# Score and plain products of different heads in one round, longer products in halves, one bank for small products

## The chip, the cores and the metric

The kernel runs on one core of one Trainium2 chip. The metric is the device time of one execution in microseconds (us), and the time of a kernel is the median of its runs. Three runs of the kernel before took 552.23, 553.81 and 554.02 us.

## The reference

The kernel computes one transformer block in fp32 on a batch of 8 sequences with 512 tokens of 128 channels: layer norm, attention with 16 heads of 8 channels, a residual, a second layer norm, and a mixture of 8 experts with the two best experts per token and a capacity of 512 tokens each.

```
x = layernorm(x)                       # 8 x 512 x 128
xw    = einsum('bhtd,hde->bhte', x_h, w_att_val)
att   = softmax(einsum('bhte,bhse->bhts', xw, x_h) / sqrt(8))
o     = einsum('bhts,bhsd->bhtd', att, x @ wv_w.T + wv_b)
x     = x + o @ out_w.T + out_b
logits = relu(xn @ rw1 + rb1) @ rw2 + rb2        # xn = layernorm(x)
vals, ids = top_k(logits, 2); probs = softmax(vals)
pos   = cumsum(one_hot(ids)) - 1                 # place within the expert, dropped from 512 on
eo[e] = relu(disp[e] @ ew1[e] + eb1[e]) @ ew2[e] + eb2[e]
out   = x + sum over the two experts of eo[ids, pos] * probs
```

## The kernel before

Work is laid out in groups G of four heads, four groups to a batch, 32 groups in all, and each group has eight slots j. One loop over G and j, the same on every engine, is the order in which each engine takes its work; nothing is scheduled by a planner, and engines meet by semaphores alone. The loop runs over eight groups more in front and eight behind, for work that runs ahead of attention or follows it.

A slot has on TensorE:

- two **scores** (`score`, L451), transposed score products of two heads of a pair. Keys and queries are split into bf16 parts and stacked on 64 rows for each head, so head 0 of a pair lies in rows 0 to 63 and head 1 in rows 64 to 127 of the same tile. ScalarE takes the exponential of each (L642) and writes `probs`.
- two **plain** products (`plain`, L462), queries against keys without the transposition, again one for each head of a pair, for a group that comes one or two later. VectorE reduces each to its row maxima (L927); GpSimd and two transposing DMAs bring them into the queries before the scores of that group begin.
- in odd slots the **values** product (`values`, L476): four heads, each on a column tile of 32, accumulated in one bank (`acc`) that is read out every second group. An fp32 matmul stands in the trace as two matmuls, so a values product is eight.
- in nearly every even slot one **small** product (`small`, L482 to L541): the transposes avT, oT, zT and yT, the q/v projection (qv), the output projection (out), the router's four products hid, logT and logit, and the running count of the routing (rank). The table `SMALL` says in which slot each stands, which engine reads it, and for which batch it is. In a full batch of 32 slots 15 of 16 even slots have one.

The order of a slot on TensorE is score of head 0, plain of head 0, score of head 1, plain of head 1, longer product.

PSUM has eight banks of 512 fp32 columns. Bank 3 is `acc`. Banks 0 to 2 are a ring for all that ScalarE reads: scores and small products alike, in the order of the loop (`act_bank`). Banks 4 to 7 are a ring of four for all that VectorE reads: plain products, avT, out, logit and the last two rank (`dve_bank`). A product waits until the one that used its bank last has been read:

```
need(pe, act_read, act_turn("exp", G, 2 * j + i) - ACT_BANKS)
need(pe, dve_read, dve_turn("plain", X, 2 * u + i) - DVE_BANKS)
```

After the loop come the router of the last batches, and eight experts one after the other (L568 transposes, L577 first layer, L591 second layer), each fed by DMA.

Of the kernel before, what the change touches and what calls it, by code (L numbers as in the profile page):

```python
# [27 lines left out]
P = 128  # L28
# [21 lines left out]
ACT_BANKS, BANK_ACC, DVE_BANKS = 3, 3, 4  # L50
# [23 lines left out]
def live(i, n):  # L74

    return 0 <= i < n
# [48 lines left out]
def turns():  # L125

    act, dve = {}, {}
    for G in range(FIRST, LAST):
        for j in range(SLOTS):
# [13 lines left out]
ACT_TURN, DVE_TURN = turns()  # L143


# [5 lines left out]
def dve_turn(name, i, part=0):  # L151
    return DVE_TURN[name, i, part] + 1 if i >= 0 else 0

# [6 lines left out]
def build(nc, x, w_att, wv_w, wv_b, out_w, out_b, rw1, rb1, rw2, rb2, ew1, eb1, ew2, eb2, out):  # L160
# [7 lines left out]
    with ExitStack() as ctx:  # L168
# [116 lines left out]

        act_full, act_read = sem("act_full"), sem("act_read")
        dve_full, dve_read = sem("dve_full"), sem("dve_read")
# [135 lines left out]
        def _(pe):  # L423
# [20 lines left out]
            def score(G, j, i):  # L444

                st, pair = j // 2, j % 2
                if j == 0 and i == 0:
                    pe.wait_ge(*landed(mT_in, G))
                need(pe, act_read, act_turn("exp", G, 2 * j + i) - ACT_BANKS)
# [4 lines left out]
            def plain(X, u, i):  # L454

                pair, tt = u // TT, u % TT
                if u == 0 and i == 0:
                    pe.wait_ge(*landed(kT_in, X))
                    pe.wait_ge(*landed(qT_in, X))
                need(pe, dve_read, dve_turn("plain", X, 2 * u + i) - DVE_BANKS)  # L460
                head = slice(STACK * i, STACK * i + STACK)
                pe.matmul(dve_bank("plain", X, 2 * u + i), qs[X % 2][head, pair, tt * P:(tt + 1) * P],  # L462
                          ks[X % 4][head, pair, :], start=True, stop=True).then_inc(dve_full, 1)

            def values(G, st):
# [3 lines left out]
                if st == 0:  # L469
                    if n == 0:  # L470
                        need(pe, av_out, G // 2)
                    pe.wait_ge(act_read, act_turn("qv", G // GB, 1))
# [7 lines left out]
            def token_transposes(bank, tile):  # L480
                for tt in range(TT):
# [3 lines left out]
            def small(name, reader, i, part):  # L485
                if reader == "act":
                    need(pe, act_read, act_turn(name, i, part) - ACT_BANKS)
                    bank = act_bank(name, i, part)
                else:
                    need(pe, dve_read, dve_turn(name, i, part) - DVE_BANKS)  # L490
                    bank = dve_bank(name, i, part)
                if name == "avT":
                    pe.wait_ge(av_out, i + 1)
                    mm = token_transposes(bank, lambda tt: av[:, tt * P:(tt + 1) * P])
                elif name == "oT":
                    pe.wait_ge(dve_read, dve_turn("avT", GB // 2 * i + GB // 2 - 1))
                    mm = token_transposes(bank, lambda tt: o_tok[:, tt, :, :].rearrange("p h d -> p (h d)"))
                elif name == "zT":
                    for tt in range(TT):
                        pe.wait_ge(z_done, TT * i + tt + 1)  # L500
                        mm = pe.transpose(bank[:, tt * P:(tt + 1) * P], z[i % 2][:, tt, :], ident[:, :])  # L501
                elif name == "yT":
                    for tt in range(TT):
                        pe.wait_ge(y_norm, TT * i + tt + 1)
                        mm = pe.transpose(bank[:, tt * P:(tt + 1) * P], rec[i % RECS][:, tt, 0, 0:C], ident[:, :])
                elif name == "qv":
                    pe.wait_ge(act_read, act_turn("zT", i))
                    for n in range(2):
                        tt = 2 * part + n
                        mm = pe.matmul(bank[:, n * 2 * C:(n + 1) * 2 * C], zT[:, tt * P:(tt + 1) * P],  # L510
                                       w_qv[:, :, :].rearrange("p a c -> p (a c)"), start=True, stop=True)
                elif name == "out":
                    pe.wait_ge(act_read, act_turn("oT", i))
                    for tt in range(TT):
# [816 lines left out]
```

## Time and profile before

| | before |
|---|---|
| median of 3 runs | 553.81 us |
| the profiled execution | 554.34 us |
| its span, first to last instruction | 552.6 us |
| mean granted TensorE clock | 0.928 |
| TensorE busy (matmul) | 483.2 us, 87% |
| VectorE busy | 422.3 us, 76% |
| ScalarE busy | 342.4 us, 62% |
| GpSimd busy | 331.6 us, 60% |

Busy times and shares are of the span. Matmuls overlap in the trace, and a line's busy time counts overlapping time once. The main loop over the 32 groups lies between some 39 us (first score) and 424 us; the router of the last batches follows, the experts lie between 463 and 525 us, and the last DMAs and sums close the span. All rows below are from the profiled execution.

### The profile page before, as it was taken

The numbers are of one execution on the slowest core, as the hardware profiler recorded it, in microseconds if no ns is written. First come the engines' busy times: TensorE is split into PE (matmuls) and PEld (weight loads), VectorE is DVE, ScalarE is ACT, GpSimd is POOL, SyncE is SP. The second block draws the span as 40 slices with busy tenths as digits, with TensorE's granted clock in tenths as the row PEclk, the third lists the DMA queues.
The fourth block names the chain that finished last, engine by engine and source line by source line (L and its number), as shares of the span: only waits on it lengthen the run. The fifth ranks groups of instructions, "written<-read, shape, count | busy, mean of one in ns | idle before, by whom it ended". The sixth has DMA issues, their size and how long they took to land.

```text
span 552.6 us, 9668 instructions
## 1 busy us (share of the span) xinstructions
PE 483.2 (87%) x2975; PEld 171.2 (31%) x2975; DVE 422.3 (76%) x997; ACT 342.4 (62%) x666; POOL 331.6 (60%) x761
## 2 busy tenths in 40 slices
PE   3599999999999999999999999999998624999920
PEld 2132223222322332232233223223222312677720
DVE  6899899988998999899989989998941430344453
ACT  2028877888888888878787887887796111222100
POOL 5965444545385658858885885787375574254540
PEclk9559999999999999999999999999999575999975
DMA  7346656456554454362533444264110002245258
GB/s 207 59 76 120 107 140 115 95 117 116 124 102 99 105 103 96 72 90 43 96 62 58 67 77 83 37 104 59 19 25 3 5 4 59 84 122 145 63 187 301
DMA packets 127915, 50.39 MB, mean 91 GB/s; under 512 B 105850, under 2 KB 120012, under 8 KB 127864
## 3 DMA queue, kind: packets, MB, share of 16 engines
q1 hardware_dynamic: 123064, 44.82, 38.9%
q0 software_dynamic: 3072, 2.52, 1.6%
q10 hardware_dynamic: 1728, 2.43, 1.2%
q8 instruction: 24, 0.39, 0.3%
q14 instruction: 27, 0.22, 0.1%
HBM read 13.64 MB, written 14.78 MB: 51 GB/s over the span
## 4 chain that ended last, share of the span: by engine, by line
PE 75%; DMA 6%; DVE 5%; POOL 4%; issue 4%; ACT 3%; SPq 2%; POOLq 0%; ACTq 0%; DVEq 0%
PE ps L476 20%; PE ps L451 16%; PE ps L462 11%; PE ps L577 6%; PE ps L591 5%; PE ps L520 5%; PE ps L510 3%; ACT probs L642 3%; PE ps L482 2%; POOL dispatched_rows L1251 2%; DVE neg_max L927 2%; PE ps L515 2%; DMA qm<-qa 1%; DMA probs<-expert_rows 1%; PE ps L524 1%
## 5 line engine op out<-in xcount | busy, mean ns | idle before, releaser
L927 DVE TENSOR_REDUCE neg_max<-ps 128x1 f32<-128x512 f32 x512 | 322.6, 681 | 30.3 <-PE ps L462 28.7
L642 ACT ACTIVATE probs<-ps 128x512 f32<-128x512 f32 x512 | 275.1, 600 | 57.9 <-PE ps L451 57.5
L476 PE MATMUL ps<-probs,va 128*25 128x512 f32 x1024 | 135.6, 602 | 0.1
L462 PE MATMUL ps<-ks,qs 64*128 64x512 bf16 x512 | 128.9, 390 | 0.6 <-DVE neg_max L927 0.5
L451 PE MATMUL ps<-qm,ks 64*128 64x512 bf16 x512 | 124.8, 387 | 4.5 <-ACT probs L642 1.7
L451 PEld LDWEIGHTS ps<-qm,ks 64*128 64x128 bf16 x512 | 32.2, 92 | 176.7 <-ACT probs L642 143.9
L1251 POOL DMA_INDIRECT dispatched_rows<-rec,slot x56 | 56.0, 1000 | 17.5 <-issue 15.7
L1132 POOL TENSOR_SCALAR qa<-neg_max 128x16 bf16<-128x16 f32 x32 | 8.4, 263 | 82.0 <-DVE neg_max L927 81.9
L1295 POOL DMA_INDIRECT expert_rows<-q,meta x32 | 31.3, 979 | 37.2 <-DVE q L995 31.4
L462 PEld LDWEIGHTS ps<-ks,qs 64*128 64x128 bf16 x512 | 35.7, 96 | 20.9 <-DVE neg_max L927 13.3
L520 PE MATMUL ps<-yT,rw_s 128*128 128x512 f32 x64 | 37.8, 683 | 0.8 <-ACT yT L676 0.8
L476 PEld LDWEIGHTS ps<-probs,va 128*25 128x25 f32 x1024 | 18.6, 102 | 49.3 <-issue 25.2
L577 PE MATMUL ps<-xT,w 128*128 128x512 f32 x64 | 31.6, 637 | 1.5 <-ACT xT L700 0.8
L591 PEld LDWEIGHTS ps<-w,hT 128*128 128x128 f32 x256 | 29.8, 192 | 5.1 <-issue 5.1
L591 PE MATMUL ps<-w,hT 128*128 128x128 f32 x256 | 29.9, 275 | 0.9 <-DVE hT L981 0.9
L676 ACT ACTIVATE hid<-ps,b_hid 128x512 f32<-128x512 f32 x32 | 22.0, 689 | 8.6 <-PE ps L520 7.0
L700 ACT ACTIVATE xT<-ps 128x512 f32<-128x512 f32 x8 | 4.8, 597 | 36.3 <-PE ps L568 36.3
L991 DVE TENSOR_TENSOR yb<-ps,b 128x256 f32<-128x256 f32 x14 | 5.9, 424 | 26.5 <-PE ps L591 26.5
L704 ACT ACTIVATE hT<-ps,b_hid 128x512 f32<-128x512 f32 x16 | 11.0, 687 | 17.6 <-PE ps L577 16.9
L676 ACT ACTIVATE zT<-ps 128x512 f32<-128x512 f32 x8 | 4.8, 602 | 26.0 <-PE ps L501 26.0
L510 PE MATMUL ps<-w_qv,zT 128*128 128x256 f32 x64 | 20.3, 448 | 0.6 <-ACT w_out L630 0.6
L835 DVE TENSOR_TENSOR logits<-ps,rb_row 128x32 f32<-128x32 f32 x8 | 1.5, 183 | 25.1 <-PE ps L529 25.1
(158 smaller groups left out, 550.1 us busy)
## 6 DMA issues: line engine op xcount, KB each, us to landing
expert_rows<-blank SPq DMA_DIRECT2D x16, 256.0 KB, 2.9
w<-in_L_ffn_ew_dram SPq DMA_DIRECT2D x16, 256.0 KB, 3.1
probs<-expert_rows SPq DMA_DIRECT2D x16, 256.0 KB, 5.3
dispatched_rows<-blank SPq DMA_DIRECT2D x4, 520.0 KB, 3.1
rec_l<-dispatched_rows SPq DMA_DIRECT2D x8, 260.0 KB, 3.8
x_all<-in_L_attn_x_dram SPq DMA_DIRECT2D x8, 256.0 KB, 4.4
out_dram<-probs ACTq DMA_DIRECT2D x8, 256.0 KB, 4.7
dispatched_rows<-rec,slot POOLq DMA_INDIRECT x64, 2.2
```

Of the source, the lines that this page charges most:

```text
L451: pe.matmul(act_bank("exp", G, 2 * j + i), ks[G % 4][head, pair, st * P:(st + 1) * P], qm[G % 2][head, pair, :], start=True, stop=True).th ...
L462: pe.matmul(dve_bank("plain", X, 2 * u + i), qs[X % 2][head, pair, tt * P:(tt + 1) * P], ks[X % 4][head, pair, :], start=True, stop=True). ...
L476: mm = pe.matmul(acc[32 * h:32 * h + VSTEP, :], va[b % 3][:, st, at:at + VSTEP], probs[:, st, h, :], start=(n == 0 and st == 0), stop=(n = ...
L510: mm = pe.matmul(bank[:, n * 2 * C:(n + 1) * 2 * C], zT[:, tt * P:(tt + 1) * P], w_qv[:, :, :].rearrange("p a c -> p (a c)"), start=True, ...
L520: mm = pe.matmul(bank, rw1_s[:, part * P:(part + 1) * P], yT[:, :], start=True, stop=True)
L577: pe.matmul(ps[:, 2 + c, :], w1[r][:, c * P:(c + 1) * P], xT[r][:, :], start=True, stop=True).then_inc(h_full, 1)
L591: mm = pe.matmul(into, hT[r][:, c, n * P:(n + 1) * P], w2[r][:, c, :], start=(c == 0), stop=(c == HC - 1))
L642: act.activation(probs[:, st, 2 * pair + i, :], act_bank("exp", G, 2 * j + i), ACT.Exp, scale=SCALE).then_inc(act_read, 1)
L676: act.activation(dst, src, func, bias=bias).then_inc(act_read, 1)
L927: v.tensor_reduce(neg_max[X % 2][:, pair, tt, i, :], dve_bank("plain", X, 2 * u + i), AXIS.X, ALU.max, negate=True).then_inc(dve_read, 1)
L1251: pool.indirect_dma_start(out=rec_d, out_offset=bass.IndirectOffsetOnAxis(ap=slot[k % RECS][:, c, tt, :].bitcast(U32), axis=0), in_=rec[k ...
L1295: pool.indirect_dma_start(out=y_d, out_offset=bass.IndirectOffsetOnAxis(ap=meta[r][:, n, 1:2].bitcast(U32), axis=0), in_=y[r][:, n, :], in ...
```

## The change

The order within a slot is new. Its two rounds are: score of head 0, plain of head 1, first half of the longer product; then score of head 1, plain of head 0, second half. Halves are 256 of 512 columns, or two of four transposes or token tiles. Rank alone is not split and stands in the second half.

The banks are new too. Banks 0 to 2 hold scores alone, banks 4 to 6 plain products alone, and bank 7 all small products while the 32 groups run; before and after them, small products go round over the four banks of an engine that are free then. Small products have semaphores of their own: `light_full` when one is done, `light_act` and `light_dve` when ScalarE or VectorE has read one. The first half of a small product waits until the last user of its bank was read.

```
-ACT_BANKS, BANK_ACC, DVE_BANKS = 3, 3, 4
+ACT_BANKS, BANK_ACC, DVE_BANKS, BANK_LIGHT = 3, 3, 3, 7
...
             for name, reader, i, part in small_uses(G, j):
-                mine = act if reader == "act" else dve
-                mine[name, i, part] = len(mine)
-    return act, dve
+                bank = (BANK_LIGHT if 0 <= G < NG else BANK_LIGHT - len(light) % (DVE_BANKS + 1) if G >= NG
+                        else (len(light) + 3) % (ACT_BANKS + 1) if len(light) % (ACT_BANKS + 1) else BANK_LIGHT)
+                read[reader] += 1
+                light[name, i, part] = len(light) + 1, bank, read[reader], used.get(bank)
+                used[bank] = reader, read[reader]
+    return act, dve, light
...
-            def plain(X, u, i):
+            def plain(X, u, n):
 
-                pair, tt = u // TT, u % TT
+                pair, tt, i = u // TT, u % TT, 1 - n
...
-            def values(G, st):
+            def values(G, st, part):
...
+                cols = slice(T // 2 * part, T // 2 * (part + 1))
...
-                    mm = pe.matmul(acc[32 * h:32 * h + VSTEP, :], va[b % 3][:, st, at:at + VSTEP], probs[:, st, h, :],
-                                   start=(n == 0 and st == 0), stop=(n == 1 and st == TT - 1))
-                mm.then_inc(av_part, 1)
+                    mm = pe.matmul(acc[32 * h:32 * h + VSTEP, cols], va[b % 3][:, st, at:at + VSTEP],
+                                   probs[:, st, h, cols],
+                                   start=(n == 0 and st == 0 and part == 0),
+                                   stop=(n == 1 and st == TT - 1 and part == 1))
+                if part == 1:
+                    mm.then_inc(av_part, 1)
...
-            def small(name, reader, i, part):
-                if reader == "act":
-                    need(pe, act_read, act_turn(name, i, part) - ACT_BANKS)
-                    bank = act_bank(name, i, part)
-                else:
-                    need(pe, dve_read, dve_turn(name, i, part) - DVE_BANKS)
-                    bank = dve_bank(name, i, part)
+            def small(name, i, part, n):
+
+                bank = light_bank(name, i, part)
+                _, at, _, former = LIGHT[name, i, part]
+                if n == 0 and at > BANK_ACC and at != BANK_LIGHT:
+                    pe.wait_ge(dve_read, len(DVE_TURN))
+                if n == 0 and former:
+                    pe.wait_ge(light_act if former[0] == "act" else light_dve, former[1])
+                tiles = range(TT // 2 * n, TT // 2 * (n + 1))
+                cols = slice(T // 2 * n, T // 2 * (n + 1))
...
-                    pe.wait_ge(act_read, act_turn("yT", i))
-                    mm = pe.matmul(bank, rw1_s[:, part * P:(part + 1) * P], yT[:, :], start=True, stop=True)
+                    pe.wait_ge(light_act, light_reads("yT", i))
+                    mm = pe.matmul(bank[:, cols], rw1_s[:, part * P:(part + 1) * P], yT[:, cols], start=True, stop=True)
...
-                elif name == "rank":
+                elif name == "rank" and n == 1:
...
-                    for i in range(2):
+                    for n in range(2):
                         if live(G, NG):
-                            score(G, j, i)
+                            score(G, j, n)
                         if live(X, NG):
-                            plain(X, u, i)
-                    if j == 1 and live(G - 1, NG):
-                        values(G - 1, TT - 1)
-                    elif j % 2 and j > 1 and live(G, NG):
-                        values(G, (j - 3) // 2)
-                    for use in small_uses(G, j):
-                        small(*use)
+                            plain(X, u, n)
+                        if j == 1 and live(G - 1, NG):
+                            values(G - 1, TT - 1, n)
+                        elif j % 2 and j > 1 and live(G, NG):
+                            values(G, (j - 3) // 2, n)
+                        for name, reader, i, part in small_uses(G, j):
+                            small(name, i, part, n)
```

The instruction order changes on TensorE alone; ScalarE, VectorE, GpSimd and SyncE take the same instructions in the same order as before. Two places on TensorE follow, both in a batch in the middle. A row is line, operation, destination and sources, and the shape of the destination. L451 and L475 are scores, L462 and L486 plain products, L476 and L501 values, L520 and L550 the router's hid.

TensorE before, a router slot and the values slot behind it:

```order
L451 MATMUL ps<-qm,ks 128x512
L462 MATMUL ps<-ks,qs 128x512
L451 MATMUL ps<-qm,ks 128x512
L462 MATMUL ps<-ks,qs 128x512
L520 MATMUL ps<-yT,rw_s 128x512
L451 MATMUL ps<-qm,ks 128x512
L462 MATMUL ps<-ks,qs 128x512
L451 MATMUL ps<-qm,ks 128x512
L462 MATMUL ps<-ks,qs 128x512
L476 MATMUL ps<-probs,va 25x512 x4
```

TensorE after, the same two slots:

```order
L475 MATMUL ps<-qm,ks 128x512
L486 MATMUL ps<-ks,qs 128x512
L550 MATMUL ps<-yT,rw_s 128x256
L475 MATMUL ps<-qm,ks 128x512
L486 MATMUL ps<-ks,qs 128x512
L550 MATMUL ps<-yT,rw_s 128x256
L475 MATMUL ps<-qm,ks 128x512
L486 MATMUL ps<-ks,qs 128x512
L501 MATMUL ps<-probs,va 25x256 x4
L475 MATMUL ps<-qm,ks 128x512
L486 MATMUL ps<-ks,qs 128x512
L501 MATMUL ps<-probs,va 25x256 x4
```

The long product that stood once behind four bf16 matmuls now stands twice, with half the columns, each time behind two.

TensorE after, a slot without a small product and the values slot behind it (before, nine rows: four bf16 matmuls, four more, and one L476 of four heads):

```order
L475 MATMUL ps<-qm,ks 128x512
L486 MATMUL ps<-ks,qs 128x512
L475 MATMUL ps<-qm,ks 128x512
L486 MATMUL ps<-ks,qs 128x512
L475 MATMUL ps<-qm,ks 128x512
L486 MATMUL ps<-ks,qs 128x512
L501 MATMUL ps<-probs,va 25x256 x4
L475 MATMUL ps<-qm,ks 128x512
L486 MATMUL ps<-ks,qs 128x512
L501 MATMUL ps<-probs,va 25x256 x4
```

Here three rounds of a score and a plain product follow each other before the first half of the values, and one stands between the halves.

## Rows read from the trace of the kernel before

**Rows 1.** The page: TensorE's share, its granted clock by slices, the chain by engine.

```profile
PE 483.2 (87%) x2975; PEld 171.2 (31%) x2975; DVE 422.3 (76%) x997; ACT 342.4 (62%) x666; POOL 331.6 (60%) x761
...
PEclk9559999999999999999999999999999575999975
...
PE 75%; DMA 6%; DVE 5%; POOL 4%; issue 4%; ACT 3%; SPq 2%; POOLq 0%; ACTq 0%; DVEq 0%
PE ps L476 20%; PE ps L451 16%; PE ps L462 11%; PE ps L577 6%; PE ps L591 5%; PE ps L520 5%; PE ps L510 3%; ACT probs L642 3%; PE ps L482 2%; POOL dispatched_rows L1251 2%; DVE neg_max L927 2%; PE ps L515 2%; DMA qm<-qa 1%; DMA probs<-expert_rows 1%; PE ps L524 1%
```

**Rows 2.** Table by stretches: one batch; busy us of each engine (and instructions).

```profile
core 0: us, PE busy (x) PEld busy (x) DVE busy (x) ACT busy (x) POOL busy (x), PEclk, DMA share, GB/s
...
182.40:231.60 49.20, 48.94 (x331) 14.37 (x327) 45.83 (x99) 40.82 (x81) 35.61 (x87) 1.00 0.46 95
```

**Rows 3.** Timeline of TensorE, router and values slot: start us, us, operation.

```profile
216.99 0.39 PE L451 MATMUL ps<-qm,ks 64*128 64x512 bf16 x2
217.22 0.38 PE L462 MATMUL ps<-ks,qs 64*128 64x512 bf16 x2
217.53 1.13 PE L520 MATMUL ps<-yT,rw_s 128*128 128x512 f32 x2
218.59 0.41 PE L451 MATMUL ps<-qm,ks 64*128 64x512 bf16 x2
218.82 0.40 PE L462 MATMUL ps<-ks,qs 64*128 64x512 bf16 x2
219.15 1.06 PE L476 MATMUL ps<-probs,va 128*25 128x512 f32 x8
220.14 0.39 PE L451 MATMUL ps<-qm,ks 64*128 64x512 bf16 x2
```

**Rows 4.** Timeline of TensorE's weight loads; in brackets idle time before, and releaser.

```profile
206.33 0.09 PEld L451 LDWEIGHTS ps<-qm,ks 64*128 64x128 bf16 x1 [0.38 <-ACT probs L642]
...
219.15 0.15 PEld L476 LDWEIGHTS ps<-probs,va 128*25 128x25 f32 x8 [0.42 <-issue]
```

**Rows 5.** The chain that ended last, in the expert stage: start us, us, what.

```profile
478.01 3.44 PE ps L577 x8
481.45 3.57 PE ps L591 x32
485.02 0.44 PE ps L568 x4
```

**Rows 6.** Timeline of TensorE: slots without small product, with yT, with avT.

```profile
198.90 0.39 PE L451 MATMUL ps<-qm,ks 64*128 64x512 bf16 x2
199.13 0.38 PE L462 MATMUL ps<-ks,qs 64*128 64x512 bf16 x2
199.34 0.38 PE L451 MATMUL ps<-qm,ks 64*128 64x512 bf16 x1
...
201.56 0.39 PE L451 MATMUL ps<-qm,ks 64*128 64x512 bf16 x2
...
204.71 0.39 PE L451 MATMUL ps<-qm,ks 64*128 64x512 bf16 x2
...
205.25 0.66 PE L505 MATMUL ps<-ident,rec 128*128 128x128 f32 x4
205.84 0.39 PE L451 MATMUL ps<-qm,ks 64*128 64x512 bf16 x1
...
207.85 0.39 PE L451 MATMUL ps<-qm,ks 64*128 64x512 bf16 x2
...
211.14 0.39 PE L451 MATMUL ps<-qm,ks 64*128 64x512 bf16 x2
...
213.84 0.39 PE L451 MATMUL ps<-qm,ks 64*128 64x512 bf16 x2
```

**Rows 7.** Timeline of ScalarE, the two exponentials of the yT slot.

```profile
205.19 1.08 ACT L642 ACTIVATE probs<-ps 128x512 f32<-128x512 f32 x2 [0.21 <-PE ps L451]
```

**Rows 8.** Timeline of VectorE, four reductions of a pair of slots without small product.

```profile
80.90 2.48 DVE L927 TENSOR_REDUCE neg_max<-ps 128x1 f32<-128x512 f32 x4 [0.18 <-PE ps L462]
```

More of the change, by code:

```diff
@@ L125, in turns @@
 def turns():
-    act, dve = {}, {}
+    act, dve, light = {}, {}, {}
+    read, used = {"act": 0, "dve": 0}, {}
     for G in range(FIRST, LAST):
@@ L152, in dve_turn, with light_turn, light_reads @@
     return DVE_TURN[name, i, part] + 1 if i >= 0 else 0
+def light_turn(name, i, part=0):
+    return LIGHT[name, i, part][0] if i >= 0 else 0
+def light_reads(name, i, part=0):
+    return LIGHT[name, i, part][2] if i >= 0 else 0
+EARLY = sum(len(small_uses(G, j)) for G in range(FIRST, 0) for j in range(SLOTS))
 def half(i):
@@ L498, in small @@
+                    mm = token_transposes(bank, lambda tt: o_tok[:, tt, :, :].rearrange("p h d -> p (h d)"), tiles)
                 elif name == "zT":
-                    for tt in range(TT):
+                    for tt in tiles:
                         pe.wait_ge(z_done, TT * i + tt + 1)
@@ L502, in small @@
                 elif name == "yT":
-                    for tt in range(TT):
+                    for tt in tiles:
                         pe.wait_ge(y_norm, TT * i + tt + 1)
@@ L506, in small @@
                 elif name == "qv":
[L507 to L511, printed above, removed]
+                    pe.wait_ge(light_act, light_reads("zT", i))
+                    tt = 2 * part + n
+                    mm = pe.matmul(bank[:, n * 2 * C:(n + 1) * 2 * C], zT[:, tt * P:(tt + 1) * P],
+                                   w_qv[:, :, :].rearrange("p a c -> p (a c)"), start=True, stop=True)
                 elif name == "out":
-                    pe.wait_ge(act_read, act_turn("oT", i))
-                    for tt in range(TT):
+                    pe.wait_ge(light_act, light_reads("oT", i))
+                    for tt in tiles:
                         mm = pe.matmul(bank[:, tt * C:(tt + 1) * C], oT[:, tt * P:(tt + 1) * P], w_out[:, :],
@@ L605, in _ @@
             pe.wait_ge(act_read, len(ACT_TURN))
+            for reader, done in (("act", light_act), ("dve", light_dve)):
+                pe.wait_ge(done, sum(use[1] == reader for G in range(FIRST, LAST) for j in range(SLOTS)
+                                     for use in small_uses(G, j)))
             pe.wait_ge(dve_read, len(DVE_TURN))
@@ L645, in read_out @@
             def read_out(name, i, part):
-                src = act_bank(name, i, part)
+                src = light_bank(name, i, part)
                 func, bias = ACT.Copy, 0.0
@@ L660, in read_out @@
                     need(act, split_done, GB * (i - 1))
-                    act.wait_ge(act_full, act_turn(name, i, part))
+                    act.wait_ge(light_full, light_turn(name, i, part))
                     act.activation(q[i % 2][:, tiles, :], both[:, :, 0, :], ACT.Copy)
@@ L673, in read_out @@
                     dst = logT[:, :]
-                    need(act, dve_full, dve_turn("logit", i - 1))
-                act.wait_ge(act_full, act_turn(name, i, part))
-                act.activation(dst, src, func, bias=bias).then_inc(act_read, 1)
+                    need(act, light_full, light_turn("logit", i - 1))
+                act.wait_ge(light_full, light_turn(name, i, part))
+                act.activation(dst, src, func, bias=bias).then_inc(light_act, 1)
             for G in range(FIRST, LAST):
@@ L924, in maximum @@
                     need(v, m_done, X - 1)
-                for i in range(2):
-                    v.wait_ge(dve_full, dve_turn("plain", X, 2 * u + i))
-                    v.tensor_reduce(neg_max[X % 2][:, pair, tt, i, :], dve_bank("plain", X, 2 * u + i), AXIS.X,
+                for n in range(2):
+                    v.wait_ge(dve_full, dve_turn("plain", X, 2 * u + n))
+                    v.tensor_reduce(neg_max[X % 2][:, pair, tt, 1 - n, :], dve_bank("plain", X, 2 * u + n), AXIS.X,
                                     ALU.max, negate=True).then_inc(dve_read, 1)
@@ L1257, in add_bias @@
             def add_bias(b):
-                need(pool, dve_read, dve_turn("out", b - 1))
+                need(pool, light_dve, light_reads("out", b - 1))
                 pool.tensor_tensor(x_bo[:, :, :], x_all[:, b, :, :],
```

91 lines of the change are left out of this document (48 added, 43 removed).

## The prediction

> **What bounds the kernel now.** I read the page first. TensorE is busy 87% of the span, its clock digit is 9 in all of the main stage, and three quarters of the chain that ended last are TensorE's, the three product lines of the main loop in front [rows 1]. The reader is to see that one engine fills the middle of the span and that its clock is at the upper of its two levels there. Then the table by stretches: in one batch of 49.20 us TensorE is busy 48.94, VectorE 45.83, ScalarE 40.82 [rows 2]. VectorE is close behind, which caps any gain: if TensorE became free, a batch could not go below about 45.8.
>
> Busy is not the same as needed, so the third view is TensorE's timeline. One slot there is two scores, two plain products, then one longer product. [Rows 3] is a router slot (L520) and the values slot behind it. The two scores start as one (x2 in 0.39 us altogether), the two plain products together 0.23 later: matmuls that use the lower and the upper 64 rows run side by side. So the four take two rounds of 0.23, not four. The longer product starts 0.31 after the plain round, lasts 1.06 (L520) or 0.99 (L476) until the next score, and the pair of slots takes 220.14 - 216.99 = 3.15.
>
> How much of that is work? The expert stage has the same kinds of product back to back: eight passes of 512 fp32 columns in 3.44 (0.43 each), 32 of 128 columns in 3.57 (0.11 each), four transposes in 0.44 [rows 5]. An fp32 product is two such passes, 0.86. So L520 pays 1.06 - 0.86 = 0.20 after its passes, the values 0.99 - 0.86 = 0.13, and before each there is 0.31 - 0.23 = 0.08. These gaps stand only where TensorE goes over between 64-row products and another kind: the score that follows a plain product directly starts 0.21 after it (199.13 to 199.34 [rows 6]), no gap at all. **A slot pays two such changes of kind, 0.21 to 0.28 us together.**
>
> The second thing in the timeline is a wait. In the slot behind the yT transposes the second score starts 0.49 after the first (its weights load at 206.33, the first score starts at 205.84 [rows 4, 6]), and that weight load names ScalarE. ScalarE's two exponentials of the slot before end at 205.19 + 1.08 = 206.27 [rows 7]: scores and ScalarE's small products share three banks, and that bank had not been read. This round trip makes the pair 207.85 - 204.71 = 3.14 although its products need less, the same 3.15 as the router pair. A pair with avT, which lies in VectorE's banks, takes 213.84 - 211.14 = 2.70, a pair without a small product 201.56 - 198.90 = 2.66 [rows 6].
>
> **The change part by part.** (1) Scores and plain products no longer go in two rounds in a row. A score and the plain product of the other head go together (one round, other halves of the rows), then half of the longer product, then the other score and plain product, then the other half. Columns streamed are the same. The number of changes of kind doubles, from two a slot to four. With the durations of [rows 3, 5, 6], each half being the round and 0.31 to the product's start, half the passes, and the gap behind them:
> - values: 2 x (0.31 + 0.43 + 0.13) = 1.74
> - router and q/v products: 2 x (0.31 + 0.43 + 0.20) = 1.88
> - four transposes (0.59 before the next score, 0.44 of it streaming, so a gap of 0.15): 2 x (0.31 + 0.22 + 0.15) = 1.36
> - rank, which is not split: one round more in front, 0.23 + 0.31 + 0.59 = 1.13, taking its product like the transposes'
> - no small product: 0.44, as now (198.90 to 199.34)
>
> The first weight load of a half is not hidden either; it is inside the gaps as measured.
>
> (2) Banks. ScalarE's ring of three holds scores alone. A score then waits for an exponential three scores back; at one score per 0.87 us that is 2.6 us of room for a round trip of some 1.6 (204.71 to 206.27). So the 0.49 wait goes. What is late next is TensorE itself, and in pairs without a small product VectorE: its four reductions take 2.48 [rows 8], so I put 2.50 there though TensorE would need 0.44 + 1.74 = 2.18.
>
> (3) VectorE's ring goes from four banks to three and holds plain products alone. Three at 0.87 are 2.6 us, a reduction is 0.62 [rows 8]. Hidden behind TensorE's longer slots; should VectorE's other work pile up more than 1.5 us, the plain product waits, and behind it in TensorE's queue the half product and the next score, for which ScalarE waits.
>
> (4) One bank for all small products: the first half of each waits until the one before it was read. Between them lies a values slot of 1.74, against reads of 0.6 to 0.7 us. I cost it at nothing. If that cover went, the second score and plain product would stand behind the wait, so both readers would starve with it.
>
> Pairs of slots over the 128 of the main loop, counted from the table of uses: 61 with a router, q/v, out, logT or logit product, all costed as the router pair, 1.88 + 1.74 - 3.15 = +0.47, is +28.7. 15 with avT: 1.36 + 1.74 - 2.70 = +0.40, +6.0. 20 with zT, yT or oT: 3.10 - 3.15, -1.0. 6 with rank: 2.87 - 3.15, -1.7. 26 without: 2.50 - 2.66, -4.2. **Sum +27.8.** Before and after the main loop halves of one product follow each other without a change of kind, as in [rows 5]: nothing, at most +1.
>
> The extra changes, bounded from both sides. Below: they cost nothing; then VectorE sets the pace at 45.8 of 49.2 per batch, 8 x 3.4 = -27. Above: a whole drain is exposed every time. A score lasts 0.39 and the next matmul may start after 0.23 [rows 3], so a drain is 0.16; the two more changes of a slot then add 0.32 instead of the 0.24 that I have on the mean. Over some 224 split slots that is +18 more. I take the measured gaps, as they are for these very changes.
>
> The Trainium skill, TensorE: Matmul & The Clock Gate, section Single matmul latency, puts an isolated warm matmul at (398 + N)/2.4 ns, some 166 ns over its streaming; TensorEngine Tiling (Array Packing), Key Properties, says that a change of tiling mode drains the engine. By these two the upper figure would hold, an estimate of +46 in all; the trace agrees on the drain (0.16) and shows gaps of 0.08 to 0.20 at the changes, so part of it lies under other work.
>
> The sum against the profiled execution's own 554.34 is 582.1. That execution stands 0.5 over the median 553.81, so I say 582.
>
> **Rivals.**
> - A, full drains: 582 + 18 = 600. For it: the drain of 0.16. Against it: gaps of 0.08 in front of every product.
> - B, the issue of instructions becomes the bound, since a half values slot is ten weight loads and ten matmuls in 0.87. In the expert stage a load and its matmul never go faster than 0.11; ten would be 1.12, 0.5 more per values slot, 128 x 0.5 = +64: 646. Against it: eight loads of values in 0.15 [rows 4].
> - C, faster: the gaps belong to the product and its weights, not to the change, and a half pays half of them. Then only the 0.49 waits go, and VectorE bounds: 554 - 27 = 527 at best, 533 with a fifth of the gain lost to its side work. It decides if a values half followed by a score takes 0.76 or less instead of 0.87. Against it: the four transposes take 0.44 between their own kind and 0.59 in front of scores, which is a gap without half.
> - D, no change: half of each extra gap hidden, 224 x 0.12 = 27 less: 555.
> - E, a new wait in the one small bank or VectorE's three, 0.2 us in each of some 100 pairs: 602. Against it: VectorE's room in a batch grows from 3.4 us to some 7.
> - F, the score and plain product of two heads don't run side by side as two scores do; then each half grows by 0.23, 256 x 0.46 = +118: 700. Against it: nothing in [rows 3] distinguishes the four but their rows and banks.
>
> **How the numbers follow.** Forecast 0.72 (572 to 596 by itself: gaps of 0.04 us more or less per slot), A 0.10, B 0.03, C 0.06, D 0.04, E 0.04, F 0.01. The range 566 to 606 takes in the forecast, A and E, and leaves out B, C, D and F. A measurement of this kernel tells no less than 0.3%, 1.7 us. Faster: C and a little, 0.06. Same: most of D, 0.04. Slower: 0.90.
>
> **What would show it.** In the changed trace: the next score 0.55 to 0.57 after a values half starts, and 0.31 from the plain product to the half; score and plain product starting together; no second score waiting 0.49 for ScalarE; values slots of 1.74 and router pairs of 3.6; a batch near 53 us with VectorE still at some 45 busy; pairs without a small product near 2.5 with VectorE releasing TensorE. The forecast is wrong if halves take 0.76 (C), over 1.0 (B, F), or if TensorE's weight loads name VectorE or the small bank's reader for more than a few us (E).

## Result, and the profile after

| | before | after |
|---|---|---|
| median | 553.85 us (4 runs) | 582.37 us (4 runs, 580.74 to 584.67) |
| the profiled execution | 554.34 us | 582.93 us |
| its span | 552.6 us | 581.2 us |
| TensorE busy | 483.2 us | 515.8 us |
| matmuls on TensorE | 2975 | 4127 |

The ratio to the kernel before is 1.0525, with a 95% interval from 1.0483 to 1.0567. The forecast was 582.

The page after, the lines that answer to [rows 1]: busy times, TensorE's granted clock by slices, the chain by engine.

```profile
PE 515.8 (89%) x4127; PEld 208.2 (36%) x4127; DVE 434.3 (75%) x997; ACT 364.2 (63%) x666; POOL 330.5 (57%) x761
...
PEclk9558999999999999999999999999999775899985
...
PE 84%; DMA 4%; DVE 4%; issue 3%; POOL 3%; SPq 1%; ACT 0%; POOLq 0%; DVEq 0%; ACTq 0%
```

The clock is at its upper level through the main stage, as before, but it rises later: 6.7 us behind the first score (at 47.2 us), where it had risen 0.9 us behind it (at 39.7 us). ScalarE is gone from the chain (0% for 3%), and TensorE has 84% of it for 75%. The table by stretches, for one batch of 32 slots from its first score to the next batch's (columns as in [rows 2]):

```profile
189.59:243.01 53.42, 53.42 (x475) 19.05 (x472) 47.59 (x99) 43.75 (x81) 34.71 (x84) 1.00 0.50 93
```

A batch takes 53.42 us for some 49.2, and TensorE is busy in all of it. Now the slots that [rows 3] showed, a router slot and the values slot behind it; timeline of TensorE:

```profile
218.94 0.39 PE L475 MATMUL ps<-qm,ks 64*128 64x512 bf16 x1
218.94 0.39 PE L486 MATMUL ps<-ks,qs 64*128 64x512 bf16 x1
219.26 0.70 PE L550 MATMUL ps<-yT,rw_s 128*128 128x256 f32 x2
219.89 0.39 PE L475 MATMUL ps<-qm,ks 64*128 64x512 bf16 x1
219.89 0.39 PE L486 MATMUL ps<-ks,qs 64*128 64x512 bf16 x1
220.21 0.70 PE L550 MATMUL ps<-yT,rw_s 128*128 128x256 f32 x2
220.84 0.39 PE L475 MATMUL ps<-qm,ks 64*128 64x512 bf16 x1
220.85 0.39 PE L486 MATMUL ps<-ks,qs 64*128 64x512 bf16 x1
221.16 0.63 PE L501 MATMUL ps<-probs,va 128*25 128x256 f32 x8
221.73 0.39 PE L475 MATMUL ps<-qm,ks 64*128 64x512 bf16 x1
...
222.61 0.39 PE L475 MATMUL ps<-qm,ks 64*128 64x512 bf16 x1
```

Score and plain product start together, the half product 0.32 later, and the next score 0.63 behind a router half and 0.57 behind a values half. The router slot is 220.84 - 218.94 = 1.90, the values slot 222.61 - 220.84 = 1.77, the pair 3.67 for 3.15. The rows that answer to [rows 6], with yT, without a small product, and with rank:

```profile
215.79 0.39 PE L475 MATMUL ps<-qm,ks 64*128 64x512 bf16 x1
...
217.17 0.39 PE L475 MATMUL ps<-qm,ks 64*128 64x512 bf16 x1
...
218.05 0.39 PE L475 MATMUL ps<-qm,ks 64*128 64x512 bf16 x1
...
209.91 0.39 PE L475 MATMUL ps<-qm,ks 64*128 64x512 bf16 x1
...
212.11 0.39 PE L475 MATMUL ps<-qm,ks 64*128 64x512 bf16 x1
...
236.78 0.39 PE L475 MATMUL ps<-qm,ks 64*128 64x512 bf16 x1
...
237.68 0.39 PE L475 MATMUL ps<-qm,ks 64*128 64x512 bf16 x1
```

The score after the yT slot's end (217.17) is followed by the second one at 218.05, which is 0.88 later and one values half behind it: nothing waits. The pair is 3.15 as before, with all of it work now. The pair without a small product takes 212.11 - 209.91 = 2.20, and the rank slot 237.68 - 236.78 = 0.90.

### The profile page after: what moved, and what is told of

Its sections match the earlier page's. It is cut to its first block, busy times and chain, and to the rows that moved or that the text cites. A ratio compares the mean times of both kernels' runs of the same rounds, so it can differ in the third digit from the quotient of the medians.

```text
span 581.2 us, 12007 instructions
## 1 busy us (share of the span) xinstructions
PE 515.8 (89%) x4127; PEld 208.2 (36%) x4127; DVE 434.3 (75%) x997; ACT 364.2 (63%) x666; POOL 330.5 (57%) x761
## 3 DMA queue, kind: packets, MB, share of 16 engines
q10 hardware_dynamic: 1728, 2.43, 1.1%
## 4 chain that ended last, share of the span: by engine, by line
PE 84%; DMA 4%; DVE 4%; issue 3%; POOL 3%; SPq 1%; ACT 0%; POOLq 0%; DVEq 0%; ACTq 0%
PE ps L475 26%; PE ps L501 24%; PE ps L550 6%; PE ps L608 5%; PE ps L622 5%; PE ps L486 4%; PE ps L540 3%; PE ps L510 3%; PE ps L545 2%; POOL dispatched_rows L1285 2%; DVE neg_max L961 1%; PE ps L554 1%; PE ps L559 1%; DMA probs<-expert_rows 1%; DMA x_all<-in_L_attn_x_dram 1%
## 5 line engine op out<-in xcount | busy, mean ns | idle before, releaser
L961 DVE TENSOR_REDUCE neg_max<-ps 128x1 f32<-128x512 f32 x512 | 334.4, 686 | 43.0 <-PE ps L486 40.5
L676 ACT ACTIVATE probs<-ps 128x512 f32<-128x512 f32 x512 | 295.9, 599 | 69.4 <-PE ps L475 64.9
L486 PE MATMUL ps<-ks,qs 64*128 64x512 bf16 x512 | 196.0, 401 | 0.6 <-DVE neg_max L961 0.4
L475 PE MATMUL ps<-qm,ks 64*128 64x512 bf16 x512 | 189.6, 389 | 0.3 <-ACT va L710 0.3
L501 PE MATMUL ps<-probs,va 128*25 128x256 f32 x2048 | 162.2, 389 | 0.1
L475 PEld LDWEIGHTS ps<-qm,ks 64*128 64x128 bf16 x512 | 45.2, 93 | 157.7 <-issue 114.7
L501 PEld LDWEIGHTS ps<-probs,va 128*25 128x25 f32 x2048 | 37.4, 102 | 59.7 <-issue 34.4
L486 PEld LDWEIGHTS ps<-ks,qs 64*128 64x128 bf16 x512 | 45.6, 93 | 19.9 <-DVE neg_max L961 16.8
L550 PE MATMUL ps<-yT,rw_s 128*128 128x256 f32 x128 | 44.5, 440 | 0.8 <-ACT yT L710 0.8
L550 PEld LDWEIGHTS ps<-yT,rw_s 128*128 128x128 f32 x128 | 20.8, 198 | 14.6 <-issue 13.8
L869 DVE TENSOR_TENSOR logits<-ps,rb_row 128x32 f32<-128x32 f32 x8 | 1.5, 192 | 27.8 <-PE ps L559 27.8
```

What stands on the lines that cost most here:

```text
L475: pe.matmul(act_bank("exp", G, 2 * j + i), ks[G % 4][head, pair, st * P:(st + 1) * P], qm[G % 2][head, pair, :], start=True, stop=True).th ...
L486: pe.matmul(dve_bank("plain", X, 2 * u + n), qs[X % 2][head, pair, tt * P:(tt + 1) * P], ks[X % 4][head, pair, :], start=True, stop=True). ...
L501: mm = pe.matmul(acc[32 * h:32 * h + VSTEP, cols], va[b % 3][:, st, at:at + VSTEP], probs[:, st, h, cols], start=(n == 0 and st == 0 and p ...
L550: mm = pe.matmul(bank[:, cols], rw1_s[:, part * P:(part + 1) * P], yT[:, cols], start=True, stop=True)
L676: act.activation(probs[:, st, 2 * pair + i, :], act_bank("exp", G, 2 * j + i), ACT.Exp, scale=SCALE).then_inc(act_read, 1)
L961: v.tensor_reduce(neg_max[X % 2][:, pair, tt, 1 - n, :], dve_bank("plain", X, 2 * u + n), AXIS.X, ALU.max, negate=True).then_inc(dve_read, 1)
```

## The experiments

Eleven kernels were run. Most are one cell of a table of three choices: which head's plain product stands in a round with a score (the same head's or the other's), the banks (of the kernel before, or of the change), and the longer products (whole, or in halves between the rounds).

| order of heads | banks | products | us | |
|---|---|---|---|---|
| same | old | whole | 553 | the kernel before |
| other | old | whole | 542.0 | e8 |
| same | new | whole | 554.7 | e9 |
| other | new | whole | 547.4 | e1 |
| other | new | halves behind each other | 549.7 | e2 |
| other | new | values in halves, small whole | 559.4 | e5 |
| other | new | small in halves, values whole | 567.2 | e6 |
| other | old | halves apart | 581.1 | e4 |
| other | new | halves apart | 582.4 | the changed kernel |
| same | new | halves apart | 803.9 and 837.4 | e3, partly at the lower clock |

### Is it the halves, or the change of kind between them?

e1_whole keeps the banks and the order of heads of the change, with whole products behind both rounds:

```
 for n in range(2):
     score(G, j, n); plain(X, u, n)
-    values(..., n); small(..., n)          # a half each
+values(...); small(...)                    # whole
```

> The new banks and the new pairing of heads, but each longer product whole behind both rounds, so two changes of kind a slot as before. Theory (the extra changes of kind are the whole loss, and the banks alone would gain): values slots 1.53, hid slots 1.60, pairs with yT, zT, oT 2.66 in place of 3.15, VectorE's own 45.8 us of a batch sets the pace: 533 us, between 526 and 543. Rival 1 (the single small bank and VectorE's three banks cost, which the longer slots of the change only hid): 555 or more, with TensorE's weight loads naming VectorE or the reader of the small bank. Rival 2 (the new order of heads costs, not the halves): about 580.

Measured: 547.44 us, ratio 0.9904 (0.9871 to 0.9937). So the halves cost 35 us, and the rest of the change gains 6. But the forecast was 533: free slots are at 1.53 and 1.59, nearly as said, the pairs behind avT and out are not. Where 2.66 was forecast, pairs with oT take 3.36 on the mean and those with zT 2.84; the pair without a small product that follows zT takes 3.04. The waits of TensorE for VectorE's reductions in the whole of e1 (in all, times, longest), and one of them in the timeline of an oT pair:

```profile
PEld ps L486 <- DVE neg_max L962: 35.1, 89, 1.3
```

```profile
190.26 0.39 PE L486 MATMUL ps<-ks,qs 64*128 64x512 bf16 x1 [0.16 <-DVE neg_max L962]
```

Before, the same line was 13.3 us in 27 waits; in the changed kernel it is 16.8 us in 36. This is the half of e1's first rival that names VectorE's three banks, and e10 below tests it. The other half, a wait in the one small bank, does not show: in the main loop of e1 no small product names its bank's reader.

e2_halves_adjacent has all the instructions of the change, with both rounds first and the two halves behind each other:

```
-for n in range(2): score(n); plain(n); half(n)
+for n in range(2): score(n); plain(n)
+for n in range(2): half(n)
```

> As the changed kernel, with the products in halves, but both rounds of scores and plain products stand first and the two halves behind each other: the instructions of the change with two changes of kind a slot in place of four. Theory (a gap belongs to a change of kind): the second half follows without a gap, values slots 1.53 to 1.57, 533 to 541 us, within 8 us of the same with whole products. Rival (halving itself costs: twice the weight loads and matmuls, or a drain after each half): values slots 1.70 or more, 560 to 582 us.

Measured: 549.74 us, ratio 0.9934 (0.991 to 0.9959), 2.3 us over e1. The absolute figure missed as e1's did; the difference was within the 8 us. Timeline of TensorE in e2, router and values slot:

```profile
219.75 0.39 PE L475 MATMUL ps<-qm,ks 64*128 64x512 bf16 x1
...
220.29 1.13 PE L550 MATMUL ps<-yT,rw_s 128*128 128x256 f32 x4
221.35 0.39 PE L475 MATMUL ps<-qm,ks 64*128 64x512 bf16 x1
...
221.89 1.06 PE L501 MATMUL ps<-probs,va 128*25 128x256 f32 x16
222.89 0.39 PE L475 MATMUL ps<-qm,ks 64*128 64x512 bf16 x1
```

Twice the matmuls and weight loads, and the router product takes the 1.06 of [rows 3] and the values 1.00 for 0.99. Halving is free within the intervals; putting 64-row products between the halves is not. From e2 to the changed kernel, 549.7 to 582.4, the same instructions with twice the changes of kind are 32.6 us longer, 0.15 us for each of some 224 split slots on the mean, and 0.24 in a free values slot (1.77 for 1.53). That settles the rival of e2 and, with the half's 0.57 and 0.63 in the changed kernel, rival C. The Trainium skill, TensorEngine Tiling (Array Packing), Key Properties, says that changing the tiling mode drains the engine; these two kernels agree that such a change costs time. Whether the gap is a drain or a first weight load that is not hidden stays open: in the changed kernel's trace the first weight load of a half starts no earlier than its product (both at 219.26 in the rows above), and no run separates the two.

e5_values_halved and e6_small_halved split only one of the two kinds:

```
-    values(..., n); small(..., n)
+    values(..., n)                         # e5: small(...) whole behind both rounds
+    small(..., n)                          # e6: values(...) whole behind both rounds
```

> The changed kernel with only the values products in halves; small products whole behind both rounds. 128 of the 224 split slots. Theory (each split slot costs TensorE 0.24 us, but where VectorE sets the pace, in the pairs without a small product and behind avT, that is hidden): values slots 1.77, hid pairs 3.37, pairs without a small product 2.43 in place of 2.74: 556 us (552 to 561). Rival (every extra change of kind costs the same wherever it stands, 35 us x 128/224 over e1_whole): 567 us.

> The changed kernel with only the small products in halves, values whole: 96 of the 224 split slots. Theory (the same): hid pairs 3.43, avT pairs 2.91, pairs without a small product as in e1_whole: 567 us (563 to 571), more than with the values in halves although fewer slots are split. Rival (every extra change costs the same, 35 us x 96/224 over e1_whole): 562 us.

Measured: 559.38 us (1.0076 to 1.0125) and 567.15 us (1.0211 to 1.0252). Fewer split slots cost more, so the price isn't the same everywhere, and the rival of equal price falls. In e5 the pairs without a small product go from 2.74 to 2.51 on the mean by the scores' starts, which pays part of the added time; in e6 they stay at 2.73. That pair was forecast for e5 at 2.43, and e5 is 3 us over the theory's middle. The two costs over e1 are 11.9 and 19.7, together 31.6, where both at once cost 34.9: each alone hides partly under waits for VectorE that e1 has anyway, both together less. The hid pairs show it: 0.14 longer than in e1 with the values in halves, 0.19 with the small products, 0.43 with both.

### What the banks do

e4_old_banks has rounds and halves of the change on the banks and semaphores of the kernel before:

```
-bank = light_bank(name, i, part); wait for its former reader (light_act, light_dve)
+bank = act_bank(...) or dve_bank(...); wait for act_read or dve_read, three or four turns back
```

> The new order, rounds and halves, but the banks and semaphores of the kernel before: a ring of three for scores and ScalarE's small products, a ring of four for plain products and VectorE's. Theory (with a score every 0.7 to 0.9 us the round trip through ScalarE fits the old ring too, so the new banks give the changed kernel nothing): 582 us, within 3 us of the changed kernel. Rival (the banks take the waits away, the order doesn't): the 0.49 us waits stay in the pairs with zT, yT, oT and rank, 26 of them, 592 to 596 us.

Measured: 581.07 us, ratio 1.05 (1.0462 to 1.0539), the same as the changed kernel within the intervals. With halves the wait for ScalarE behind yT is gone on the old banks too: the yT pairs take 3.15 as in the changed kernel, and the second score of the values slot behind yT comes 0.88 after the first, one values half. Timeline of TensorE in e4:

```profile
215.19 0.39 PE L451 MATMUL ps<-qm,ks 64*128 64x512 bf16 x1
...
216.07 0.39 PE L451 MATMUL ps<-qm,ks 64*128 64x512 bf16 x1
```

Only the rank pairs (2.91 for 2.67) and half of the qv pairs (3.75 for 3.67) still show the shared ring. Against that, pairs without a small product take 2.32 on the mean for 2.43, with four banks for VectorE in place of three. So with halves the spacing of the scores alone removes the wait, and the new banks add nothing. That they can remove it where products are whole, e9 below shows.

e7_whole_dve4 is e1 with two banks for scores and four for plain products:

```
-ACT_BANKS, BANK_ACC, DVE_BANKS, BANK_LIGHT = 3, 3, 3, 7
+ACT_BANKS, BANK_ACC, DVE_BANKS, BANK_LIGHT = 2, 2, 4, 7
```

> Whole products with new banks as in e1_whole, but two banks for scores and four for plain products in place of three and three. e1_whole missed its forecast by 14 us, and its plain products wait for VectorE in the pairs behind avT and out (35 us named). Theory (VectorE's work comes in bursts that three banks don't bridge, while ScalarE's round trip has room to spare): one bank more takes about a third of these waits, 543 us (538 to 549), below e1_whole. Rival (two banks for scores bring the wait for ScalarE back): 553 or more, with score weight loads naming ScalarE and second scores 0.25 us and more late.

Measured: 560.28 us, ratio 1.0132 (1.0105 to 1.0158). The rival was right: score loads name ScalarE, and a first score now stands still for half a microsecond. The waits and one place in the timeline of TensorE, in e7:

```profile
PEld ps L475 <- ACT probs L677: 180.2, 321, 1.2
```

```profile
202.94 0.38 PE L475 MATMUL ps<-qm,ks 64*128 64x512 bf16 x1
203.85 0.39 PE L475 MATMUL ps<-qm,ks 64*128 64x512 bf16 x1 [0.53 <-ACT probs L677]
203.85 0.39 PE L486 MATMUL ps<-ks,qs 64*128 64x512 bf16 x1
204.34 0.39 PE L475 MATMUL ps<-qm,ks 64*128 64x512 bf16 x1
```

In e1 that line of waits is 127.3 us in 199 waits. The fourth bank does help VectorE: pairs with oT take 2.94 in e7 for 3.36 in e1. But with two banks for scores the pairs with yT go from 2.65 to 2.94 and those without a small product from 2.74 to 2.94, and that is more.

e10_whole_half_max tests that VectorE took the rest of e1's gain, and e11_after_half_max does the same to the changed kernel:

```
-v.tensor_reduce(neg_max[...], dve_bank("plain", X, 2 * u + n), AXIS.X, ...
+v.tensor_reduce(neg_max[...], dve_bank("plain", X, 2 * u + n)[:, 0:T // 2], AXIS.X, ...
```

> e1_whole with less work on VectorE: the row maxima are taken over 256 of the 512 columns, which leaves out half of each reduction, some 0.27 us of 512 instructions. Theory (VectorE's pace is what took 14 us of e1_whole's gain): the waits for VectorE go and TensorE's own sum and ScalarE's in pairs without a small product remain, 529 us (524 to 536). Rival (the gain was lost elsewhere, in the single small bank or in semaphore waits): 543 to 547 us.

> The changed kernel with row maxima over 256 of the 512 columns, which leaves out half of each of VectorE's 512 reductions. Theory (in the changed kernel VectorE binds only in the 26 pairs without a small product): these go from 2.43 to TensorE's 2.20, all others stay: 576 us (574 to 579). Rival (VectorE still holds TensorE up elsewhere, as it does in e1_whole, which lost 18 us by the same edit): 565 us.

Measured: 529.03 us (0.953 to 0.9591) and 575.27 us (1.0366 to 1.0401). Both theories hold. In e10 the pairs with oT and zT are back at 2.65. The same edit gives 18 us where products are whole and 7 where they are in halves. In e11 the pairs without a small product go from 2.43 to 2.24 on the mean, 4.9 us in all, and the other kinds stay where they were; the first score comes 3.1 us earlier (37.4 for 40.5 us), as reductions ahead of it are shorter too. In its main loop the changed kernel is bound by TensorE nearly everywhere; whole products leave VectorE as the next bound.

### What the order of heads does

e3_same_head is the changed kernel with score and plain product of the same head in a round:

```
-pair, tt, i = u // TT, u % TT, 1 - n
+pair, tt, i = u // TT, u % TT, n
```

(VectorE's two reductions of a slot take the heads in the order of the products, in the changed kernel too, so their index goes along here and in e8 and e9.)

> The changed kernel with one edit: a round takes the score and the plain product of the same head, which lie in the same 64 rows. Theory (only matmuls in different rows run side by side): each round takes 0.45 in place of 0.23, a values slot 2.22 in place of 1.77, over some 208 slots +94 us: 676 us (665 to 690). Rival (the four matmuls of a slot overlap whatever their rows, as long as their banks differ): 582 us.

Measured: two runs, 803.87 us at a mean granted clock of 0.775 and 837.4 us at 0.722, 128 and 161 over the theory. The trace is that of the second. The table by stretches (columns as in [rows 2]) and three pieces of TensorE's timeline in e3, at 226, at 228 and at 238 us:

```profile
108.23:173.92 65.69, 65.69 (x464) 19.64 (x461) 47.35 (x86) 43.92 (x78) 24.80 (x64) 1.00 0.40 81
200.00:228.00 28.00, 28.00 (x210) 7.89 (x209) 19.39 (x37) 18.48 (x36) 7.58 (x23) 1.00 0.27 58
232.00:282.00 50.00, 50.00 (x202) 11.44 (x204) 22.80 (x48) 19.23 (x34) 15.68 (x38) 0.50 0.22 47
```

```profile
225.54 0.39 PE L475 MATMUL ps<-qm,ks 64*128 64x512 bf16 x1
225.77 0.38 PE L486 MATMUL ps<-ks,qs 64*128 64x512 bf16 x1
226.07 0.63 PE L501 MATMUL ps<-probs,va 128*25 128x256 f32 x8
226.64 0.39 PE L475 MATMUL ps<-qm,ks 64*128 64x512 bf16 x1
...
227.74 0.39 PE L475 MATMUL ps<-qm,ks 64*128 64x512 bf16 x1
...
237.49 1.07 PE L501 MATMUL ps<-probs,va 128*25 128x256 f32 x8
238.49 0.60 PE L475 MATMUL ps<-qm,ks 64*128 64x512 bf16 x1
238.89 0.63 PE L486 MATMUL ps<-ks,qs 64*128 64x512 bf16 x1
239.45 1.07 PE L501 MATMUL ps<-probs,va 128*25 128x256 f32 x8
```

The mechanism is as the theory had it: at the upper clock the plain product starts 0.23 behind the score, and a values slot takes 227.74 - 225.54 = 2.20 (2.22 was forecast, 1.77 with different heads). A batch at the upper clock, the first row, takes 65.69 for 53.42; eight times that is +98 us, an estimate near the theory's +94. The time is not as forecast: at 230.5 us TensorE's clock falls to the lower of its two levels, 0.50 in the row, and stays there for 382 us of the main stage, though the engine was busy all the time from 60 us on. No expectation held that.

e8_old_banks_whole is the kernel before with the other head's plain product in a round, and nothing else:

> The kernel before with one edit: in a round the plain product is of the other head. Old banks, whole products. Theory (with whole products both heads' rounds overlap either way, so which head goes first changes nothing, and the old banks keep the wait for ScalarE): 553 us, within 3 us of the kernel before. Rival (the new order of heads is what gained in e1_whole): 547 us.

Measured: 542.04 us, ratio 0.9802 (0.9773 to 0.9832). My theory fell, and the rival's sign was right. e9_whole_same_head has the new banks alone:

> e1_whole with the old order of heads: new banks alone. Theory (the banks gain, and the four matmuls of a slot go in two rounds whichever head is first): 547 us, within 2 us of e1_whole. Rival (the gain needs different heads in a round): 553 us.

Measured: 554.69 us, ratio 1.0023 (1.0002 to 1.0044). Here too the theory fell, but not because the banks do nothing. Timeline of TensorE in e9, the first scores of the yT slot and of the next pair:

```profile
209.14 0.39 PE L475 MATMUL ps<-qm,ks 64*128 64x512 bf16 x2
...
211.84 0.39 PE L475 MATMUL ps<-qm,ks 64*128 64x512 bf16 x2
```

The pair takes 211.84 - 209.14 = 2.70 for 3.15: with whole products the new banks do take the wait for ScalarE away. What they gain there they lose elsewhere: pairs with oT go from 3.15 to 3.55 on the mean and those without a small product from 2.69 to 2.87, as plain products now wait 42.9 us in all for VectorE's three banks, for 13.3 before.

What I had overlooked stands in the timelines of TensorE, in the slot behind the yT transposes. Before, from the second score on (the first starts at 205.84 [rows 6]):

```profile
206.33 0.39 PE L451 MATMUL ps<-qm,ks 64*128 64x512 bf16 x1
206.56 0.38 PE L462 MATMUL ps<-ks,qs 64*128 64x512 bf16 x1
206.86 1.06 PE L476 MATMUL ps<-probs,va 128*25 128x512 f32 x8
```

In e8:

```profile
199.52 0.39 PE L451 MATMUL ps<-qm,ks 64*128 64x512 bf16 x1
199.52 0.39 PE L462 MATMUL ps<-ks,qs 64*128 64x512 bf16 x1
200.00 0.39 PE L451 MATMUL ps<-qm,ks 64*128 64x512 bf16 x1
200.01 0.39 PE L462 MATMUL ps<-ks,qs 64*128 64x512 bf16 x1
200.32 1.06 PE L476 MATMUL ps<-probs,va 128*25 128x512 f32 x8
```

The second score still waits 0.48 for ScalarE. But where the four can't start together, the order of heads decides how many rounds they take. Before, the score of head 1 waits, then the plain product of head 1 goes behind it in the same rows: the values start 206.86 - 205.84 = 1.02 after the slot's first score. In e8 both of the late round go together, and the values start 200.32 - 199.52 = 0.80 after it. That is 0.22 in each slot with such a wait: the yT, zT, oT and rank pairs go from 3.15 to 2.94, those without a small product from 2.69 to 2.55 on the mean. Over the main loop these are 5.3 and 3.7 us of 10.5. e8 is the fastest kernel of this study that leaves nothing out, 11 us under the kernel before and 40 under the changed one.

## Why the prediction was right, and where it was not

Pairs of slots from the first score to the last, by the starts of the scores in the two timelines; mean before and after, and the sum of the differences:

| pair with | n | before | after | forecast sum | measured sum |
|---|---|---|---|---|---|
| router, qv, out, logT, logit | 60 | 3.18 (by kind 3.06 to 3.24) | 3.65 (by kind 3.50 to 3.72) | +28.7 (61) | +29.6 |
| avT | 15 | 2.70 | 3.15 | +6.0 | +7.0 |
| zT, yT, oT | 20 | 3.15 | 3.15 | -1.0 | +0.1 |
| rank | 6 | 3.15 | 2.67 | -1.7 | -2.9 |
| none | 26 | 2.69 | 2.43 | -4.2 | -6.6 |
| **sum** | 127 | | | **+27.8** | **+27.2** |

The pairs of the last two groups, which have no plain products, are in the sums and not in the means, and the last pair of all has no score behind it. Of the 28.6 us between the two spans, 1.0 more lies in that last pair and 1.7 ahead of the first score (38.8 to 40.5 us), and 1.3 is won back behind the last one. The first two pairs of the loop are 1.9 us longer after than before in all, part of it the clock, which rose later in this execution. That the sum is met to 0.6 us is partly luck: its terms miss by +0.9, +1.0, +1.1, -1.2 and -2.4.

- **The gaps at a change of kind** were right in place and nearly in size: 0.32 for 0.31 ahead of a half, 0.57 and 0.63 behind it as said. Values slots are 1.77 for a forecast of 1.74, router slots 1.90 for 1.88. e2 and e1 show that the change of kind is what costs, and neither the order nor the instruction count. A half of the values with its round takes 0.89 (220.84 to 221.73), not over 1.0 (rival B) and not 0.76 (C); the gap in front of a half is 0.32 - 0.23 = 0.09 and not the 0.16 of A, whose 600 is 18 us off, and D's 555 is 27 us off. The 0.16 itself is weak ground: it rests on the end of a matmul, which the profile only models, while the gaps rest on starts.
- **Rounds side by side** were right, and rival F falls: 218.94 for both in the rows after, and 2.20 for 1.77 in e3 when they share their rows.
- **The rank slot** was mis-sized: 1.13 for a measured 0.90. I took rank's product like the transposes' 0.59; it needs 0.36 behind its start, and the rest of its time before was the wait for ScalarE.
- **Pairs without a small product** were put at VectorE's 2.50 each; they take 2.20 in a full batch, where VectorE catches up in the next, longer pairs, and up to 2.7 in the early and late groups, where they follow each other (three of them 3.06 to 3.53). The pace of VectorE was named rightly (e11), its size was 2.4 us off over 26 pairs.
- **What takes the wait for ScalarE away** was half right. I put it to the banks, which now hold scores alone. With whole products they do it (e9: 2.70 for 3.15 with yT). In the changed kernel they aren't needed: e4 shows the wait gone on the old banks, as scores one half slot apart fit the old ring. The new banks as such cost 1 us there, inside the intervals, and 5 with whole products (e1 against e8), since VectorE lost a bank.
- **The order of heads** was missing as a term of its own. It gains 11 us on the old banks with whole products (e8), and the halves then cost 39 (e4 against e8). The sum came out right all the same, as the durations that the prediction gave the slots after hold both.
- **The lower end of the range of the unknown**, that free changes of kind would give 527 to 533, assumed that VectorE can be busy without a break. e1 has two changes of kind a slot and no wait behind yT (2.65) and stands at 547, with VectorE busy 45.3 of the 48.3 us of a batch and TensorE waiting for it. That VectorE's work comes in bursts which three banks don't bridge is the reading of these waits, not a thing measured by itself. Only with half the reduction's work is 529 reached (e10).
- **Rival E** had two parts. A wait in the one small bank did not appear: the time of a batch is all TensorE's, 53.42 of 53.42. A wait on VectorE's three banks did, but small: TensorE's weight loads name VectorE for 16.8 us (13.3 before), more than the few that the prediction's own sign allowed, and it costs some 3 us in the pairs without a small product (2.43 for 2.32 in e4), not 20. VectorE's busy time in a batch is 47.6, not the 45 of the prediction, since more of its reductions now stand alone, as the next section tells.

## What to carry to other kernels

Before a product is cut so that others fit between its pieces, count the changes between kinds of matmul (64 rows, 128 rows, column tiles): in this kernel each extra there-and-back is 0.20 (logit slots, 1.73 for 1.53 in e1) to 0.31 us (hid slots, 1.90 for 1.59) of TensorE, and cutting without putting anything between was free. Where two engines feed on products of 64 rows, put products of different rows next to each other in program order: here it cost nothing when all were ready, and where one had to wait it saved a round. A wait that a change removes may have several parts of the change to thank; run each part alone, since here the part with the most code (banks) took one wait away, brought another and gained nothing, and the smallest (one index) gained 2%.

## What the runs showed of the hardware

- TensorE fell to its lower clock in the middle of e3's main stage without any idle time, at 230.5 us, after 177 us of like slots at the upper level. A values slot takes 3.92 there for 2.20 (two halves as at 237.49 to 239.45, 1.96 apart). The other run of e3, with a mean granted clock of 0.775 where the other kernels have 0.92 to 0.96, must have fallen too. The changed kernel, which differs in the rows of one matmul a round, stays at the upper level from 47 us to the end of the loop. Which property of e3 does it stays open; no run was made on it.
- Matmuls in different rows don't always start in program order. Before, in a slot where nothing waits, the score of head 1 stands third, behind the plain product of head 0; its start is with the first one's ([rows 3]: two scores in 0.39 together), and the plain products follow 0.23 later.
- A reduction of 512 columns that stands alone on VectorE shows 0.68 us, in the kernel before for instance:

```profile
80.05 0.68 DVE L927 TENSOR_REDUCE neg_max<-ps 128x1 f32<-128x512 f32 x1
```

  Four in a row show 2.48, 0.62 each ([rows 8]). In the kernel before VectorE waits 83 times for a plain product, in the changed one 169 times, so fewer of its reductions stand in a row. So the same 997 instructions of VectorE are 422.3 us busy before and 434.3 after.
